# Residual block with quantized 3x3 convolutions: which engine subtracts the low plane of the first Winograd pair

## The chip, the cores and the metric

The kernel runs on one core of one Trainium2 chip. The metric is the device time of one execution in microseconds. Time before: 1493.2 us, the median of 3 runs (1492.6 to 1494.61).

## The reference, cut to what matters

```python
def _L0_conv_ref(x, w1, alpha1, gamma1, beta1, w2, alpha2, gamma2, beta2):   # x: 32 x 128 x 56 x 56, float32
    residual = x
    out = conv3x3_decomposed(x, lsq_quantize(w1, alpha1))    # 128 -> 128 channels, padding 1, weights of 3 bits
    out = jax.nn.relu(batchnorm(out, gamma1, beta1))         # mean and variance over all images and pixels
    out = conv3x3_decomposed(out, lsq_quantize(w2, alpha2))
    out = batchnorm(out, gamma2, beta2)
    out = jax.nn.relu(out + residual)
    return out
```

## The kernel before, in words

The 128 channels lie on the partitions, and one image is one *step* g: 32 steps of the first convolution (phase 1, weights `w1T`), then 32 of the second (phase 2, `w2T`), since the batch statistics of a phase need all its images. A last stage adds the residual `x`, applies ReLU and stores; there only VectorE (L821), ScalarE (L576) and transfers work. Ten images fit on chip (`slots`); the others go out to `conv1_spill` and `conv2_spill` and come back.

In a step the 56 rows of an image are computed in two ways. Rows 0 to 35 go through a Winograd transform down the columns: nine tiles of four rows need six transformed *planes* of nine rows each, taken as three *pairs* (`PAIRS`). Rows 36 to 55, the *direct* rows, take all nine taps. TensorE reads float32 values as two parts, a *high plane* rounded to fp32r and a *low plane*, the rest, so every tap is two matmuls. The planes come about like this:

- `make_qp` and `make_v` (VectorE, L619 to L639) make the combinations `q_rows` (L622, recorded at L606) and `p_rows` (L623) of the image, and of these the six planes in `v_rows`: pair 0 by L629 and L630, pair 1 by two instructions recorded at L606, pair 2 by L639.
- `hi_pairs` (ScalarE, L457) rounds the three pairs into `v_hi`, each as soon as `v_ready` says that its pair stands; `hi_direct` (L462) does it for the direct rows into `d_hi`.
- The low planes are the difference, `v_lo` = `v_rows` - `v_hi`: pair 0 by VectorE (`lo_of_pair`, L643, counted in `lo_ready`), pairs 1 and 2 by GpSimd (`lo_of_pairs`, L418, counted in `pool_lo_ready`, two a step: `PLO = 2`). The direct rows' low plane `d_lo` is VectorE's (`lo_direct`, L648), also counted in `lo_ready`, so `LO = 2`.

TensorE (`convolve`) runs `products` for the six planes k = 0 to 5, six matmuls each at L855, into six PSUM banks, and then three `chunk`s of direct rows, 54 matmuls at L875. It waits for the low plane of pair 0 at k = 0, of pair 1 at k = 2, of pair 2 at k = 4, and for `d_lo` ahead of the first chunk. ScalarE copies two of the six banks out (L470) and VectorE adds the rest up (`first_difference` to `rows_out`, L659 to L692); these additions have an operand in PSUM.

All engines run programs written out by hand, and work in order; semaphores tie them together. VectorE's `step` makes the planes of image g + 1 while TensorE is at image g: `make_qp(g + 1)`, `lo_direct(g)`, `make_v(g + 1)`, the two differences of image g, then `lo_of_pair(g + 1, 0)`, then the sums and rows of image g and the totals (L697). Only at the start of a phase is there no image ahead: `first_planes` makes the planes of the first image alone, and TensorE waits for them. `make_v` writes `v_rows` anew, so it waits for the low planes of the image before: `pool_lo_ready` at L633 and L636. SyncE's queue loads the first residual images of the last stage into buffers that lie over the planes; `load_residual(2)` (L372) waits for the last low planes.

Of the kernel before, what the change touches and what calls it, by code (L numbers as in the profile page):

```python
# [6 lines left out]
F32 = mybir.dt.float32  # L7
F32R = mybir.dt.float32r
BF16 = mybir.dt.bfloat16
ALU = mybir.AluOpType  # L10
# [17 lines left out]
def residual_block(nc, x, w1, alpha1, gamma1, beta1, w2, alpha2, gamma2, beta2, out):  # L28
# [14 lines left out]
    PAIRS = M // 2  # L43
# [33 lines left out]
    with ExitStack() as ctx:  # L77
# [3 lines left out]
        def sem(name):  # L81
            return ctx.enter_context(nc.semaphore(name))
# [69 lines left out]
        hi_ready = sem("hi_ready")  # L152
        lo_ready = sem("lo_ready")
        pool_lo_ready = sem("pool_lo_ready")
# [18 lines left out]


        HI = PAIRS + 1
        LO = 2
        PLO = 2
        SR = 6
        RR = 4

# [18 lines left out]
        def rows_of(ap):  # L199
            return ap.rearrange("c (r w) -> c r w", w=W)  # L200

        def window(plane, r0, r1):
            at = LEAD + r0 * PITCH
            return plane[:, at:at + (r1 - r0) * PITCH].rearrange("c (r w) -> c r w", w=PITCH)[:, :, 0:W]
# [17 lines left out]
        def pair_window(half, k):  # L222
            return window(v_plane[half], 2 * k * TILES, 2 * (k + 1) * TILES)

        def pair_rows(k):
            return rows_of(v_rows[:, 2 * k * N:2 * (k + 1) * N])
# [52 lines left out]
        def _(sp):  # L279
# [75 lines left out]
            def load_residual(j):  # L355
                sp.dma_start(xbuf[j % XBUFS], xi[FINAL[j][1]]).then_inc(res_landed[j % XBUFS], 16)
# [5 lines left out]
            last_step = STEPS - 1  # L362
# [4 lines left out]
            sp.wait_ge(v_ready, STEPS * PAIRS)  # L367
            load_residual(1)

            sp.wait_ge(lo_ready, last_step * LO + 1)  # L370
            sp.wait_ge(pool_lo_ready, STEPS * PLO)
            load_residual(2)  # L372

# [25 lines left out]
        @block.gpsimd  # L399
        def _(pool):  # L400
            nc.gpsimd.memset(minus_half[:, :], -0.5).then_inc(half_ready, 1)
            nc.gpsimd.memset(ident[:, :], 0.0).then_inc(ident_zeroed, 1)
            pool.wait_ge(ident_zeroed, 1)
            nc.gpsimd.affine_select(out=ident[:, :], in_=ident[:, :], compare_op=ALU.not_equal, fill=1.0, base=0,  # L404
                                    pattern=[[-1, C]], channel_multiplier=1).then_inc(ident_ready, 1)

            for plane in (*v_plane, *d_plane):
                nc.gpsimd.memset(plane[:, 0:LEAD].bitcast(F32), 0.0).then_inc(pads_ready, 1)
                rows = (plane.shape[1] - LEAD) // PITCH
                nc.gpsimd.memset(plane[:, LEAD:LEAD + rows * PITCH].rearrange("c (r w) -> c r w", w=PITCH)  # L410
                                 [:, :, W:PITCH].bitcast(F32), 0.0).then_inc(pads_ready, 1)
            for plane in d_plane:
                nc.gpsimd.memset(plane[:, D_PLANE - 1:D_PLANE].bitcast(F32), 0.0).then_inc(pads_ready, 1)

            def lo_of_pairs(g):
                for k in (1, 2):
                    pool.wait_ge(hi_ready, g * HI + (k + 1))  # L417
                    nc.gpsimd.tensor_tensor(pair_window(1, k), pair_rows(k), pair_window(0, k).bitcast(F32),  # L418
                                            ALU.subtract).then_inc(pool_lo_ready, 1)

            pool.wait_ge(half_ready, 1)
            for k in range(2):
                with pool.Fori(k * IMAGES, (k + 1) * IMAGES) as g:  # L423
                    lo_of_pairs(g)
                pool.wait_ge(var_ready, k + 1)
                nc.gpsimd.tensor_tensor(tiny[:, 1:2], tiny[:, 0:1], minus_half[:, :], ALU.pow).then_inc(powed, 1)
# [157 lines left out]
        def _(dve):  # L584
# [20 lines left out]
            def stt(out, in0, scalar, in1):  # L605
                return nc.vector.scalar_tensor_tensor(out=out, in0=in0, scalar=scalar, in1=in1,  # L606
                                                      op0=ALU.mult, op1=ALU.add)

            def at_least(semaphore, count):
                if not (isinstance(count, int) and count == 0):  # L610
                    dve.wait_ge(semaphore, count)

            def q_of(j, n=1):
                return q_rows[:, :].rearrange("c (i f) -> c i f", f=4 * W)[:, :, j * W:(j + n) * W]

            def p_of(j):
                return p_rows[:, :].rearrange("c (i f) -> c i f", f=2 * W)[:, :, j * W:(j + 1) * W]
# [8 lines left out]
            def make_v(g):  # L626
                v = [rows_of(v_rows[:, k * N:(k + 1) * N]) for k in range(M)]
                dve.wait_ge(qp_ready, g * 2 + 1)
                nc.vector.tensor_tensor(v[0], q_of(2), q_of(1), ALU.add)  # L629
                nc.vector.tensor_tensor(v[1], q_of(2), q_of(1), ALU.subtract).then_inc(v_ready, 1)  # L630
                dve.wait_ge(qp_ready, g * 2 + 2)
                if not (isinstance(g, int) and g == 0):
                    dve.wait_ge(pool_lo_ready, g * PLO - 1)  # L633
                stt(v[2], p_of(0), 2.0, p_of(1))
                stt(v[3], p_of(0), -2.0, p_of(1)).then_inc(v_ready, 1)
                at_least(pool_lo_ready, g * PLO)  # L636
                both = v_rows[:, 4 * N:6 * N].rearrange("c (two r w) -> c r two w", two=2, w=W)
                q4 = q_rows[:, :].rearrange("c (i four w) -> c i four w", four=4, w=W)
                nc.vector.tensor_tensor(both, q4[:, :, 2:4, :], q4[:, :, 0:2, :], ALU.subtract).then_inc(v_ready, 1)  # L639

            def lo_of_pair(g, k):
                dve.wait_ge(hi_ready, g * HI + (k + 1))
                nc.vector.tensor_tensor(pair_window(1, k), pair_rows(k), pair_window(0, k).bitcast(F32),  # L643
                                        ALU.subtract).then_inc(lo_ready, 1)

            def lo_direct(g, p):
                dve.wait_ge(hi_ready, g * HI + HI)
# [20 lines left out]
            def second_sum(g):  # L668

                dve.wait_ge(sums_ready, g * SR + 3)  # L670
                nc.vector.tensor_tensor(m4, rows_of(m3[:, :]), m4, ALU.add).then_inc(sums_ready, 1)
# [35 lines left out]
            def step(g, p, b, phase, first=False, input_ready=None):  # L707
                if input_ready is not None:
                    input_ready()
                    make_qp(g + 1, p + 1)  # L710
                lo_direct(g, p)
                if input_ready is not None:
                    make_v(g + 1)
                first_difference(g)
                second_difference(g)
                if input_ready is not None:
                    lo_of_pair(g + 1, 0)
                second_sum(g)
                rows_out(g, p, b)
                if first:  # L720
                    find_shift(g, phase)
                else:
                    add_totals(g - 1, 1 - b, phase)
# [36 lines left out]
            def first_planes(g, p):  # L760
                make_qp(g, p)
                make_v(g)
                lo_of_pair(g, 0)

            dve.wait_ge(w_landed[0], 16)
            link(clip_taps(0))
# [60 lines left out]
        def _(pe):  # L827
# [8 lines left out]
            def products(g, w):  # L836
                first_step = isinstance(g, int) and g == 0
                for k in range(M):
                    if k == 0:
                        pe.wait_ge(lo_ready, g * LO + 1)  # L840
                        if not first_step:
                            pe.wait_ge(m_copied, g * 2 - 1)
                    if k == 2:
                        pe.wait_ge(pool_lo_ready, g * PLO + 1)
                    if k == 4:
                        pe.wait_ge(pool_lo_ready, g * PLO + 2)
                    if not first_step:

                        if k in (1, 2, 3):
                            pe.wait_ge(sums_ready, g * SR - (0, 4, 1, 0)[k])  # L850
                        if k in (4, 5):
                            pe.wait_ge(rows_ready, g * RR - (k - 4))
                    for kw in range(3):
                        for half in range(2):
                            last = nc.tensor.matmul(bank_run(M_BANK[k], TILES),  # L855
                                                    w[:, M_WEIGHT[k] + kw, :],
                                                    run(v_plane[half], k * TILES, (k + 1) * TILES, kw - 1),
                                                    start=(kw == 0 and half == 0), stop=(kw == 2 and half == 1))
                    last.then_inc(m_done, 1)
# [4 lines left out]
            def chunk(g, j, w):  # L864
                if j == 0:
                    pe.wait_ge(lo_ready, g * LO + LO)
                    if not (isinstance(g, int) and g == 0):
# [58 lines left out]
```

## Time and profile before

| | |
|---|---|
| median of 3 runs | 1493.2 us |
| the profiled execution | 1492.18 us, of which the span of the page is 1490.3 us |
| TensorE matmuls (PE) | 1134.6 us busy, 76% of the span, 5802 matmuls |
| VectorE (DVE) | 1128.4 us, 76% |
| ScalarE (ACT) | 854.7 us, 57% |
| GpSimd (POOL) | 298.5 us, 20% |
| mean granted TensorE clock | 0.889 |

The span is that of the slowest core, here the only one, from its first to its last instruction; the execution's own time holds 1.9 us more around it. A busy share is a mean over three stages with different limits: the first two phases lie between about 24 us and 1187 us, the last stage after them has no matmul. In a timeline each row is an instruction, or several alike in a row that are merged (x2, x3); in square brackets stands how long its engine was idle ahead of it, and what ended that. The duration of a row contains the time in which an instruction that has been issued can't go on.

### The profile page before, as it was taken

How to read it: one execution, taken by the hardware profiler on the slowest of the kernel's cores; microseconds unless marked ns; L12 is line 12 of the kernel's file. 1: busy time of each engine (PE TensorE's matmuls, PEld its weight loads, DVE VectorE, ACT ScalarE, POOL GpSimd, SP SyncE). 2: the span in 40 equal slices, each digit the busy share in tenths (PEclk: the TensorE clock that was granted, in tenths of full speed). 3: DMA queues.
4: the chain of work that ended last, by engine and by line, in shares of the span. 5: the costliest groups of instructions: out<-in, count | busy, mean ns of one | idle time of the engine just before them, and what ended most of it. 6: DMA issues, size and time to landing. Idle time of an engine off the chain costs nothing.

```text
span 1490.3 us, 18967 instructions
## 1 busy us (share of the span) xinstructions
PE 1134.6 (76%) x5802; PEld 1031.6 (69%) x5802; DVE 1128.4 (76%) x1626; ACT 854.7 (57%) x1263; POOL 298.5 (20%) x147
## 2 busy tenths in 40 slices
PE   3999999999999999599999999999999600000000
PEld 2998999999999999499999999999999600000000
DVE  7998888888888885798888888888888452322324
ACT  3555555555665554677777777777777352222234
POOL 3222222222222221322222222222222000000000
PEclk9999999999999999799999999999999855555555
DMA  4354555444442210022244555444230699999999
GB/s 164 135 197 151 193 188 195 190 172 172 172 179 108 101 43 0 1 87 87 86 172 183 194 188 195 188 172 172 86 129 33 231 414 431 430 429 429 430 430 408
DMA packets 28101, 296.88 MB, mean 199 GB/s; under 512 B 3888, under 2 KB 3888, under 8 KB 4784
## 3 DMA queue, kind: packets, MB, share of 16 engines
q1 hardware_dynamic: 22608, 245.25, 41.7%
q10 hardware_dynamic: 5472, 51.38, 8.1%
q8 instruction: 9, 0.15, 0.0%
q14 instruction: 12, 0.10, 0.0%
HBM read 174.59 MB, written 122.03 MB: 199 GB/s over the span
## 4 chain that ended last, share of the span: by engine, by line
issue 65%; DMA 17%; POOL 14%; DVE 1%; ACT 1%; POOLq 1%; ACTq 0%; DVEq 0%
POOL v_lo L418 14%; DMA slots<-conv_spill 11%; DMA out<-slots 4%; DMA xbuf<-in_x 3%; DVE slots L821 1%; ACT slots L576 1%; POOLq L423 0%; POOLq L417 0%; POOLq L77 0%; POOLq L418 0%; ACTq L580 0%; DVE tiny L748 0%; DVE affine L750 0%; DVE affine L751 0%; POOL ident L404 0%
## 5 line engine op out<-in xcount | busy, mean ns | idle before, releaser
L418 POOL TENSOR_TENSOR v_lo<-v_rows,v_hi 128x1008 fp32r<-128x1008 f32 x128 | 296.2, 2334 | 831.2 <-ACT v_hi L457 831.2
L875 PE MATMUL conv_psum<-d_hi,w1T 128*128 128x398 f32 (+2 forms) x864 | 284.6, 333 | 0.0
L875 PE MATMUL conv_psum<-d_hi,w2T 128*128 128x398 f32 (+2 forms) x864 | 284.6, 333 | 0.0
L875 PE MATMUL conv_psum<-d_lo,w1T 128*128 128x398 f32 (+2 forms) x864 | 283.3, 332 | 0.0
L875 PE MATMUL conv_psum<-d_lo,w2T 128*128 128x398 f32 (+2 forms) x864 | 283.3, 332 | 0.0
L855 PE MATMUL conv_psum<-v_hi,w2T 128*128 128x512 f32 x576 | 227.9, 396 | 18.3 <-DVE v_lo L643 18.3
L855 PE MATMUL conv_psum<-v_hi,w1T 128*128 128x512 f32 x576 | 229.2, 398 | 10.4 <-DVE v_lo L643 5.5
L488 ACT ACTIVATE squares<-slots,minus_shift 128x1008 bf16 (+3 forms) x192 | 225.0, 1172 | 8.4 <-ACT squares L488 2.9
L855 PE MATMUL conv_psum<-v_lo,w1T 128*128 128x512 f32 x576 | 229.2, 398 | 0.0
L855 PE MATMUL conv_psum<-v_lo,w2T 128*128 128x512 f32 x576 | 228.2, 396 | 0.0
L821 DVE SCALAR_TENSOR_TENSOR slots<-slots,affine,xbuf 128x3136 f32<-128x3136 f32 (+1 forms) x30 | 97.4, 3265 | 151.1 <-DMA slots<-conv_spill 146.9
L576 ACT ACTIVATE slots<-slots,affine 128x3136 f32<-128x3136 f32 (+1 forms) x34 | 93.6, 2754 | 202.8 <-DVE slots L821 202.0
L476 ACT ACTIVATE slots<-conv_psum 128x392 f32 (+3 forms) x192 | 91.5, 476 | 194.9 <-PE conv_psum L875 194.9
L457 ACT CAST v_hi<-v_rows 128x1008 fp32r<-128x1008 f32 x192 | 185.9, 1029 | 9.6 <-DVE v_rows L630 6.5
L648 DVE TENSOR_TENSOR d_lo<-slots,d_hi 128x1176 fp32r<-128x1176 f32 x64 | 88.6, 1385 | 125.1 <-ACT d_hi L462 125.1
L875 PEld LDWEIGHTS conv_psum<-d_lo,w1T 128*128 128x128 f32 x864 | 162.8, 188 | 1.3
L875 PEld LDWEIGHTS conv_psum<-d_lo,w2T 128*128 128x128 f32 x864 | 162.8, 188 | 1.3
L875 PEld LDWEIGHTS conv_psum<-d_hi,w2T 128*128 128x128 f32 x864 | 162.4, 188 | 1.4
L875 PEld LDWEIGHTS conv_psum<-d_hi,w1T 128*128 128x128 f32 x864 | 162.4, 188 | 1.3
L462 ACT CAST d_hi<-slots 128x1176 fp32r (+1 forms) x64 | 75.5, 1180 | 131.4 <-PE conv_psum L875 131.4
L606 DVE SCALAR_TENSOR_TENSOR q_rows<-slots 128x2016 f32 (+1 forms) x64 | 144.2, 2253 | 4.2 <-ACT slots L494 4.2
L855 PEld LDWEIGHTS conv_psum<-v_hi,w2T 128*128 128x128 f32 x576 | 109.1, 189 | 42.2 <-DVE v_lo L643 18.5
(75 smaller groups left out, 1509.0 us busy)
## 6 DMA issues: line engine op xcount, KB each, us to landing
conv_spill<-slots SPq DMA_DIRECT2D x44, 1568.0 KB, 6.1
slots<-conv_spill SPq DMA_DIRECT2D x44, 1568.0 KB, 10.9
slots<-in_x SPq DMA_DIRECT2D x31, 1568.0 KB, 8.9
out<-slots ACTq DMA_DIRECT2D x30, 1568.0 KB, 11.5
xbuf<-in_x SPq DMA_DIRECT2D x28, 1568.0 KB, 52.1
xbuf_w<-in_x SPq DMA_DIRECT2D x4, 1568.0 KB, 51.9
out<-slots ACTq DMA_DIRECT2D x4, 784.0 KB, 10.8
slots<-in_L_conv_w SPq DMA_DIRECT2D x2, 576.0 KB, 9.8
```

The lines of the kernel that those rows point to most:

```text
L418: nc.gpsimd.tensor_tensor(pair_window(1, k), pair_rows(k), pair_window(0, k).bitcast(F32), ALU.subtract).then_inc(pool_lo_ready, 1)
L457: nc.scalar.copy(pair_window(0, k), pair_rows(k)).then_inc(hi_ready, 1)
L462: nc.scalar.copy(window(d_plane[0], 0, D_ROWS), rows_of(slot(p + SLOTS, WINO - 1))).then_inc(hi_ready, 1)
L476: nc.scalar.activation(rows_of(slot(p + SLOTS, r0, r1)), bank_rows(CHUNK_BANK[j], r1 - r0), ACT.Identity, accum_out=sums[b][:, col:col + 1 ...
L488: nc.scalar.activation(squares[:, 0:(r1 - r0) * W], slot(p + SLOTS, r0, r1), ACT.Square, bias=minus_shift[:, phase:phase + 1], accum_out=s ...
L576: nc.scalar.activation(z, z, ACT.Relu, bias=affine[:, 1, 1:2]).then_inc(final_ready, 1)
L606: return nc.vector.scalar_tensor_tensor(out=out, in0=in0, scalar=scalar, in1=in1, op0=ALU.mult, op1=ALU.add)
L648: nc.vector.tensor_tensor(window(d_plane[1], 0, D_ROWS), rows_of(slot(p, WINO - 1)), window(d_plane[0], 0, D_ROWS).bitcast(F32), ALU.subtr ...
L821: nc.vector.scalar_tensor_tensor(out=z, in0=z, scalar=affine[:, 1, 0:1], in1=xbuf[b][:, r0 * W:r1 * W], op0=ALU.mult, op1=ALU.add).then_in ...
L855: last = nc.tensor.matmul(bank_run(M_BANK[k], TILES), w[:, M_WEIGHT[k] + kw, :], run(v_plane[half], k * TILES, (k + 1) * TILES, kw - 1), s ...
L875: last = nc.tensor.matmul(bank_run(CHUNK_BANK[j], r1 - r0), w[:, kh * 3 + kw, :], run(d_plane[half], r0 - WINO + 1, r1 - WINO + 1, kw - 1) ...
```

## The change

GpSimd subtracts all three pairs of a step, in the order 0, 1, 2; VectorE's `lo_of_pair` is gone, and `lo_ready` counts the direct rows alone. TensorE's three waits in `products`, VectorE's waits ahead of writing `v_rows` and SyncE's wait are numbered anew; for pair 0 `make_v` has a wait that was not needed while VectorE made that plane itself.

```diff
@@ -173,8 +173,8 @@
         HI = PAIRS + 1
-        LO = 2
-        PLO = 2
+        LO = 1
+        PLO = 3
@@ -367,7 +367,6 @@
             load_residual(1)
 
-            sp.wait_ge(lo_ready, last_step * LO + 1)
             sp.wait_ge(pool_lo_ready, STEPS * PLO)
             load_residual(2)
@@ -413,7 +412,7 @@
             def lo_of_pairs(g):
-                for k in (1, 2):
+                for k in range(PAIRS):
                     pool.wait_ge(hi_ready, g * HI + (k + 1))
                     nc.gpsimd.tensor_tensor(pair_window(1, k), pair_rows(k), pair_window(0, k).bitcast(F32),
                                             ALU.subtract).then_inc(pool_lo_ready, 1)
@@ -626,6 +625,8 @@
                 dve.wait_ge(qp_ready, g * 2 + 1)
+                if not (isinstance(g, int) and g == 0):
+                    dve.wait_ge(pool_lo_ready, g * PLO - 2)
                 nc.vector.tensor_tensor(v[0], q_of(2), q_of(1), ALU.add)
@@ -637,11 +638,6 @@
-            def lo_of_pair(g, k):
-                dve.wait_ge(hi_ready, g * HI + (k + 1))
-                nc.vector.tensor_tensor(pair_window(1, k), pair_rows(k), pair_window(0, k).bitcast(F32),
-                                        ALU.subtract).then_inc(lo_ready, 1)
@@ -713,8 +709,6 @@
                 second_difference(g)
-                if input_ready is not None:
-                    lo_of_pair(g + 1, 0)
                 second_sum(g)
@@ -760,7 +754,6 @@
             def first_planes(g, p):
                 make_qp(g, p)
                 make_v(g)
-                lo_of_pair(g, 0)
@@ -837,13 +830,13 @@
                     if k == 0:
-                        pe.wait_ge(lo_ready, g * LO + 1)
+                        pe.wait_ge(pool_lo_ready, g * PLO + 1)
                     if k == 2:
-                        pe.wait_ge(pool_lo_ready, g * PLO + 1)
+                        pe.wait_ge(pool_lo_ready, g * PLO + 2)
                     if k == 4:
-                        pe.wait_ge(pool_lo_ready, g * PLO + 2)
+                        pe.wait_ge(pool_lo_ready, g * PLO + 3)
```

VectorE at the start of phase 1, from the last plane of image 0 to the first planes of image 1, before (semaphores in square brackets: `hi_ready` is ScalarE's, `pool_lo_ready` GpSimd's, `x_landed` a transfer's):

```order
L639 TENSOR_TENSOR v_rows<-q_rows 128x9x2x56
L643 TENSOR_TENSOR v_lo<-v_rows,v_hi 128x18x56 [waits hi_ready]
L606 SCALAR_TENSOR_TENSOR q_rows<-slots 128x2016 [waits v_ready,x_landed1]
L623 TENSOR_TENSOR p_rows<-slots 128x1008
L648 TENSOR_TENSOR d_lo<-slots,d_hi 128x21x56 [waits hi_ready]
L629 TENSOR_TENSOR v_rows<-q_rows 128x504 [waits qp_ready]
L630 TENSOR_TENSOR v_rows<-q_rows 128x504
L606 SCALAR_TENSOR_TENSOR v_rows<-p_rows 128x504 [waits pool_lo_ready,qp_ready]
```

The same place of the change:

```order
L640 TENSOR_TENSOR v_rows<-q_rows 128x9x2x56
L605 SCALAR_TENSOR_TENSOR q_rows<-slots 128x2016 [waits v_ready,x_landed1]
L622 TENSOR_TENSOR p_rows<-slots 128x1008
L644 TENSOR_TENSOR d_lo<-slots,d_hi 128x21x56 [waits hi_ready]
L630 TENSOR_TENSOR v_rows<-q_rows 128x504 [waits pool_lo_ready,qp_ready]
L631 TENSOR_TENSOR v_rows<-q_rows 128x504
L605 SCALAR_TENSOR_TENSOR v_rows<-p_rows 128x504 [waits pool_lo_ready,qp_ready]
```

The subtraction is gone, and the first wait for GpSimd stands two instructions earlier, ahead of pair 0 of image 1. VectorE in the middle of a step, around the differences of image g, before:

```order
L660 TENSOR_TENSOR s<-m,conv_psum 128x504
L666 TENSOR_TENSOR conv_psum<-m,conv_psum 128x9x56 [waits m_done,m_copied]
L643 TENSOR_TENSOR v_lo<-v_rows,v_hi 128x18x56 [waits hi_ready]
L671 TENSOR_TENSOR conv_psum<-m,conv_psum 128x9x56 [waits sums_ready]
L678 SCALAR_TENSOR_TENSOR slots,sums<-conv_psum,d 128x9x56
```

The same place of the change:

```order
L656 TENSOR_TENSOR s<-m,conv_psum 128x504
L662 TENSOR_TENSOR conv_psum<-m,conv_psum 128x9x56 [waits m_done,m_copied]
L667 TENSOR_TENSOR conv_psum<-m,conv_psum 128x9x56 [waits sums_ready]
L674 SCALAR_TENSOR_TENSOR slots,sums<-conv_psum,d 128x9x56
L674 SCALAR_TENSOR_TENSOR slots,sums<-conv_psum,s 128x9x56 [waits sums_ready]
```

The sums of image g follow the differences at once, and nothing of image g + 1 lies between them.

## Rows read from the trace of the kernel before

**Rows 1.** The page, busy tenths in 40 slices of the span.
```profile
PE   3999999999999999599999999999999600000000
...
PEclk9999999999999999799999999999999855555555
DMA  4354555444442210022244555444230699999999
```

**Rows 2.** Waits of TensorE: total us, times, longest us.
```profile
PE conv_psum L855 <- DVE v_lo L643: 23.8, 2, 18.3
...
PE conv_psum L855 <- POOL v_lo L418: 2.4, 1, 2.4
```

**Rows 3.** One stretch: length, busy PE, PEld, DVE, ACT, POOL, PEclk, DMA share, GB/s.
```profile
140.00:540.00 400.00, 400.00 (x2047) 363.99 (x2046) 350.86 (x548) 234.26 (x412) 101.23 (x46) 1.00 0.43 161
```

**Rows 4.** Groups by line and shape: busy us, mean ns, idle time before.
```profile
L418 POOL TENSOR_TENSOR v_lo<-v_rows,v_hi 128x1008 fp32r<-128x1008 f32 x128 | 296.2, 2334 | 831.2 <-ACT v_hi L457 831.2
...
L648 DVE TENSOR_TENSOR d_lo<-slots,d_hi 128x1176 fp32r<-128x1176 f32 x64 | 88.6, 1385 | 125.1 <-ACT d_hi L462 125.1
...
L643 DVE TENSOR_TENSOR v_lo<-v_rows,v_hi 128x1008 fp32r<-128x1008 f32 x64 | 82.4, 1287 | 3.8 <-ACT v_hi L457 2.1
```

**Rows 5.** Timeline of one step of phase 1, all engines (start, duration).
```profile
394.29 1.21 DVE L643 TENSOR_TENSOR v_lo<-v_rows,v_hi 128x1008 fp32r<-128x1008 f32 x1
395.27 4.40 POOL L418 TENSOR_TENSOR v_lo<-v_rows,v_hi 128x1008 fp32r<-128x1008 f32 x2 [13.25 <-ACT v_hi L457]
399.67 2.25 DVE L606 SCALAR_TENSOR_TENSOR q_rows<-slots 128x2016 f32 x1
403.37 0.39 PE L855 MATMUL conv_psum<-v_hi,w1T 128*128 128x512 f32 x1
405.05 1.39 DVE L648 TENSOR_TENSOR d_lo<-slots,d_hi 128x1176 fp32r<-128x1176 f32 x1 [2.00 <-ACT d_hi L462]
```

**Rows 6.** Timeline of the start of phase 1.
```profile
20.49 1.03 ACT L457 CAST v_hi<-v_rows 128x1008 fp32r<-128x1008 f32 x1 [0.27 <-DVE v_rows L630]
22.79 8.87 POOL L418 TENSOR_TENSOR v_lo<-v_rows,v_hi 128x1008 fp32r<-128x1008 f32 x1 [20.80 <-ACT v_hi L457]
24.03 0.77 PE L855 MATMUL conv_psum<-v_hi,w1T 128*128 128x512 f32 x1 [5.50 <-DVE v_lo L643]
25.97 1.20 DVE L623 TENSOR_TENSOR p_rows<-slots 128x1008 f32<-128x1008 f32 x1
27.09 1.38 DVE L648 TENSOR_TENSOR d_lo<-slots,d_hi 128x1176 fp32r<-128x1176 f32 x1
28.97 0.68 DVE L630 TENSOR_TENSOR v_rows<-q_rows 128x504 f32<-128x504 f32 x1
31.62 2.13 POOL L418 TENSOR_TENSOR v_lo<-v_rows,v_hi 128x1008 fp32r<-128x1008 f32 x1
38.95 0.35 PE L875 MATMUL conv_psum<-d_hi,w1T 128*128 128x398 f32 x1
```

**Rows 7.** Timeline of the start of phase 2.
```profile
611.63 1.03 ACT L457 CAST v_hi<-v_rows 128x1008 fp32r<-128x1008 f32 x1 [3.46 <-DVE v_rows L630]
612.70 1.20 DVE L639 TENSOR_TENSOR v_rows<-q_rows 128x1008 f32<-128x1008 f32 x1
613.82 1.20 DVE L643 TENSOR_TENSOR v_lo<-v_rows,v_hi 128x1008 fp32r<-128x1008 f32 x1
615.07 0.79 PE L855 MATMUL conv_psum<-v_hi,w2T 128*128 128x512 f32 x1 [18.30 <-DVE v_lo L643]
617.02 4.28 POOL L418 TENSOR_TENSOR v_lo<-v_rows,v_hi 128x1008 fp32r<-128x1008 f32 x1
619.19 3.17 DVE L623 TENSOR_TENSOR p_rows<-slots 128x1008 f32<-128x1008 f32 x1
625.48 0.35 PE L875 MATMUL conv_psum<-d_hi,w2T 128*128 128x398 f32 x1
```

**Rows 8.** SyncE's own waits (total us, times, longest us), the third residual load.
```profile
SPq L371 <- POOL v_lo L418: 7.0, 1, 7.0
```

## The prediction

> **What bounds the kernel now.** I read the slices of the page first [rows 1]: for the two phases TensorE is busy in every slice and its granted clock is full but for the slices where a phase begins; after them it has nothing to do and the transfers are at 90% and more. So each phase is bound by TensorE and the last stage by transfers. The busy time of 140 to 540 us says it sharper [rows 3]: TensorE is busy for 400.00 of 400.00 us, VectorE for 350.86, GpSimd for 101.23. TensorE's waits [rows 2] then show where VectorE or GpSimd is on its path at all: it waited for the plane that is moved, L643, twice only (23.8 us together, the longer one, 18.3 us, at the start of phase 2), and once for a plane of GpSimd (2.4 us). These are the two starts of a phase, where no image is ahead. The change must therefore be priced at three places: in the 62 steps that are made ahead, at the start of phase 1 and at the start of phase 2.
>
> **In the steps that are made ahead: nothing.** The subtraction takes GpSimd longer than VectorE: 2.33 us in the mean against 1.29 us [rows 4]. VectorE loses 64 instructions of 1.29 us, 82 us, but it was not what TensorE waited for, so the 82 us buy nothing. What has to be seen is whether GpSimd is late. In the step shown [rows 5] the high plane of pair 0 stands at 394.3 us, when L643 starts, and TensorE begins the next image at 403.37 us. GpSimd's two subtractions took 4.40 us, so three back to back take 6.6: pair 0 is ready at 396.5, pair 1 at 398.7, pair 2 at 400.9. TensorE has 6.9 us to spare at pair 0, and more at the pairs that it reads later. A cost hides in VectorE: without L643 it reaches the totals and `q_rows` some 1.2 us earlier, at about 398.5 us instead of 399.67, while GpSimd is still at it. Operations of the two that both read two operands of SBUF do hold each other up: `p_rows` at 619.19 us took 3.17 us instead of 1.20, while GpSimd's subtraction, issued at 617.02, took 4.28 us instead of 2.13 [rows 6, 7]. So one of them waits some 2.2 us a step. If it is GpSimd, pair 2 is ready at 403.1 us, before TensorE even starts the image; if it is `q_rows`, VectorE still has it and `p_rows` done at about 404.3, and it sat idle until 405.05 for `d_hi` anyway (2.00 us here, 125.1 us over 64 steps [rows 4, 5]). The added wait in `make_v` comes after `d_lo`, at about 406.4, for a plane that was ready ten microseconds before. Covered on both sides, hence 0; were this cover gone, one microsecond a step would be 62 us.
>
> **At the start of phase 1: +1.7 us.** Pair 0's high plane ends at 20.49 + 1.03 = 21.5 us [rows 6], so GpSimd gets its first subtraction at about 21.6 instead of 22.79. But its first one took 8.87 us before, the second 2.13: 6.7 us went before it began to work. I see two readings. Either VectorE held it off, whose two-operand work runs without a gap until 28.97 + 0.68 = 29.65 us; or the first execution has a cost of its own. The rows speak for the second: at 25.97 us VectorE went from `q_rows` to `p_rows` untouched while GpSimd's subtraction was out, and at 619.19 the same `p_rows` let GpSimd in first [rows 6, 7]. A subtraction that was ready to run would have got in. The cost then lies between 28.97 - 22.79 = 6.2 us and 8.87 - 2.13 = 6.7 us, and it falls on pair 0 now: low plane at 21.6 + 6.2 + 2.1 = 29.9 to 21.6 + 8.87 = 30.5 us, where VectorE's stood at about 24. TensorE's first product goes from 24.03 to some 30.2 us. Most of the 6.2 us comes back: before, TensorE ran twelve products and stopped until 31.72 us for pair 1 (the 2.4 us [rows 2]), and its 36 products ended at 38.95. Now pairs 1 and 2 follow 2.2 us apart, ahead of TensorE, which runs through. What 36 products cost from a standstill without a stop is seen in phase 2: 615.07 to 625.48, 10.41 us [rows 7]. 30.2 + 10.4 = 40.6, that is +1.7 against 38.95, with 1.4 and 2.0 by the two ends. Bounds: if it was the port, GpSimd gets it when VectorE runs out of work, which is now after `d_lo`, 1.1 us earlier without L643 (27.4 us), and pair 0 stands at 29.5, so +1.0; if the products take as long as before without their stop, 14.92 - 2.45 = 12.5 us, +4.0. VectorE meanwhile waits at the new wait of `make_v`, some 3 us, and behind it stand image 1's planes and the rows of image 0. It waited 2.1 us two instructions later before, L643 of image 1 is gone behind it, and TensorE wants image 1 only when the three chunks of image 0 are done, so I put that at nothing.
>
> The Trainium skill, GPSIMD Engine Reference, section Instruction dispatch, says that the first call of a freshly loaded GpSimd kernel pays about 6 us to bring its code in. This trace's 8.87 us agree in kind; by that figure pair 0 would stand at about 29.7 us (an estimate), and the term would be +1.3 instead of +1.7.
>
> **At the start of phase 2: +1.0 us.** The code has run by then. Pair 0's high plane ends at 611.63 + 1.03 = 612.66 us, and with the lag of a signal the subtraction comes just after VectorE has begun L639 at 612.70 [rows 7]. GpSimd then starts when L639 is done, at 613.85, as L643 did, and needs 2.15 us instead of 1.20: TensorE starts at 616.1 instead of 615.07. Bounds: 0, if GpSimd slips in ahead of L639 (ready at 614.9), and +1.1. Pair 2 comes at about 622.5, if `q_rows`, which wants in at 617, goes ahead of it; TensorE needs it about 7.5 us after its start, at 623.6. That is close, and nothing is lost.
>
> **The last stage: nothing of its own.** It hangs on the end of phase 2 and moves with it. `load_residual(2)` waits for GpSimd's last plane [rows 8], which comes 1.2 us later; the buffer is read some 35 us after that, and SyncE's queue waits next for TensorE, which is later in any case. SyncE's dropped wait ended earlier than the one that stays.
>
> **The sum**: 0 + 1.7 + 1.0 + 0 = +2.7 us. From the profiled execution's own 1492.18 us this is 1494.9; that execution lay 1.0 us below the median of the runs shown, 1493.2, so the forecast for the median is 1495.9 us, 0.18% more. About 0.2%, 3.0 us, is what a measurement of this kernel can tell from no change.
>
> **The rivals.**
> *Slower: VectorE keeps GpSimd out at the start of phase 2.* If a run of two-operand work does shut GpSimd out (the reading that I set aside), then pair 2 of image 32, asked for at 618, waits until VectorE stops by itself, at the last instruction of `make_v` for image 33, which waits for that very plane: some 7.3 us of `q_rows`, `p_rows`, `d_lo` and four planes, until 625.3. The plane stands at 627.4, TensorE stops from 623.6 on: +3.9 us, besides +1.0 for pair 0 and +1.0 at phase 1. The sum is +5.9, 1499.1 us. It decides once the shut-out lasts more than 1.1 us over my 622.5. For it: the 8.87 us. Against it: 619.19 [rows 7].
> *Faster: the 6.7 us don't come back.* If they came from how VectorE's work happened to lie, and GpSimd gets in when L639 ends at 22.7 us, pair 0 stands at 24.85, the stop for pair 1 goes, and the products end at 24.9 + 10.4 = 35.3, 3.6 us sooner. With +1.0 at phase 2: 1490.6 us. Nothing in the rows shows GpSimd getting in there, and VectorE's next work is at hand.
> *Much slower: the steps lose their cover.* If GpSimd's three planes hold up the totals, `q_rows` and `p_rows` one after the other, 6.6 us a step, where VectorE has some 2.1 us of idle time and 1.2 us freed, it falls 3.3 us behind each step, and over 62 steps that is up to 205 us, 1698 us. It decides above 3.3 us a step. Against it: GpSimd's time is up after 6.6 us, while VectorE works on PSUM operands for 4.2 of them (395.5 to 399.67 us [rows 5]).
>
> **How the numbers follow.** My forecast 0.75, the shut-out 0.10, the early start 0.07, the lost cover 0.03, something smaller that I don't see 0.05. The forecast with its bounds reaches from +1.0 (the port at phase 1, nothing at phase 2) to +5.1 (the slow pace at phase 1, 1.1 at phase 2), from the median 1494.2 to 1498.3 us. The three runs before lay up to 1.4 us from their median; some of that goes below, where more of the chance lies. The range is 1493.3 to 1498.4 us. It leaves out the three rivals, 0.20. Slower by over 0.2% are the shut-out, the lost cover and somewhat over a third of the forecast: 0.40. Within 0.2%: the rest of the forecast and most of the early start, 0.55. Faster: 0.05.
>
> **What would show it.** Right: in the changed profile TensorE's first product of phase 1 at about 30 us and its first chunk at about 40.6, with no wait for GpSimd between; the first subtraction again some 8.9 us long and issued at 21.6; TensorE's start in phase 2 some 2.7 us later than 615.07, of which 1.0 is its own; 400 of 400 us busy in the steps. Wrong: any wait of TensorE for a low plane in a step made ahead, a second wait at the start of phase 2, or a first subtraction of 2 us.

## The result

The changed kernel takes 1489.42 us (median of 10 runs, 1489.11 to 1491.32) against 1492.9 us for the kernel before, run beside it (10 runs, 1492.13 to 1495.18): a ratio of 0.9977 with a 95% interval of 0.9969 to 0.9985. It is faster by 3.5 us, where 2.7 us more was forecast, with a range of 1493.3 to 1498.4 us: the sign was wrong, and the time lies below the range. The profiled execution took 1489.2 us, with a span of 1487.4 us: 2.9 us less than the span before. The medians lie 3.5 us apart and these two executions 2.9 or 3.0, and single executions of one kernel differ by more than that, as told at the end.

**After, waits of TensorE** (total us, times, longest us), answering to [rows 2]:

```profile
PE conv_psum L848 <- POOL v_lo L417: 25.5, 2, 19.2
```

There are two waits for a low plane, one at the start of each phase, now both for GpSimd (25.5 - 19.2 = 6.3 us and 19.2 us). The third one of before, 2.4 us for pair 1, is gone.

**After, start of phase 1** (start, duration), answering to [rows 6]:

```profile
20.50 1.03 ACT L456 CAST v_hi<-v_rows 128x1008 fp32r<-128x1008 f32 x1 [0.27 <-DVE v_rows L631]
21.57 1.20 DVE L640 TENSOR_TENSOR v_rows<-q_rows 128x1008 f32<-128x1008 f32 x1
21.62 3.14 POOL L417 TENSOR_TENSOR v_lo<-v_rows,v_hi 128x1008 fp32r<-128x1008 f32 x1 [19.63 <-ACT v_hi L456]
22.88 4.00 DVE L605 SCALAR_TENSOR_TENSOR q_rows<-slots 128x2016 f32<-128x2016 f32 x1
24.90 0.77 PE L848 MATMUL conv_psum<-v_hi,w1T 128*128 128x512 f32 x1 [6.36 <-POOL v_lo L417]
26.80 3.18 DVE L622 TENSOR_TENSOR p_rows<-slots 128x1008 f32<-128x1008 f32 x1
29.90 3.32 DVE L644 TENSOR_TENSOR d_lo<-slots,d_hi 128x1176 fp32r<-128x1176 f32 x1
35.19 0.35 PE L868 MATMUL conv_psum<-d_hi,w1T 128*128 128x398 f32 x1
```

GpSimd's first subtraction takes 3.14 us instead of 8.87: it waits until L640 is done at 22.77 us and then works for its 2.13. TensorE starts at 24.90 instead of 24.03, does not stop, and is through its 36 products at 35.19 instead of 38.95 us, where the first chunk begins: 3.76 us earlier. Now it is VectorE that waits: `q_rows`, `p_rows` and `d_lo` each contain about 2 us in which GpSimd's subtraction is at work (4.00, 3.18 and 3.32 us instead of 2.25, 1.20 and 1.38).

The stop alone was 2.45 us. Most of the rest is TensorE's clock, here before and after (columns of [rows 3]):

```profile
32.50:34.50 2.00, 2.00 (x6) 1.52 (x6) 2.00 (x2) 0.30 (x1) 1.25 (x1) 0.50 0.00 0
```

```profile
32.50:34.50 2.00, 2.00 (x10) 1.62 (x9) 2.00 (x4) 0.05 (x1) 0.00 (x0) 1.00 0.00 0
```

Behind the stop the granted clock was 0.50 (1.2 GHz), where the changed kernel, which does not stop, has 1.00 (2.4 GHz); the first slice of [rows 1] still shows a 9 there. So the 24 products behind the stop took 7.23 us (31.72 to 38.95) before, and the same 24 now take 5.56 (29.63 to 35.19): 1.67 us. Of the 0.87 us by which TensorE starts later, 0.51 come back in the first twelve products (4.73 us instead of 5.24: now they begin 0.43 us apart until 28.9 us and 0.23 from there on, before all twelve at 0.43). Together that is 2.45 + 1.67 + 0.51 - 0.87 = 3.76 us. The kernels of experiments 1, 4 and 6 below also stop there, and their granted clock falls to 0.50 behind it as well; in the others TensorE does not stop for pair 1, and its clock does not fall there.

**After, start of phase 2**, answering to [rows 7]:

```profile
608.94 1.20 DVE L640 TENSOR_TENSOR v_rows<-q_rows 128x1008 f32<-128x1008 f32 x1
608.98 3.15 POOL L417 TENSOR_TENSOR v_lo<-v_rows,v_hi 128x1008 fp32r<-128x1008 f32 x1 [9.10 <-ACT v_hi L456]
612.18 0.80 PE L848 MATMUL conv_psum<-v_hi,w2T 128*128 128x512 f32 x1 [19.16 <-POOL v_lo L417]
622.39 0.35 PE L868 MATMUL conv_psum<-d_hi,w2T 128*128 128x398 f32 x1
```

From the start of L640 to TensorE's first product it is now 612.18 - 608.94 = 3.24 us, before 615.07 - 612.70 = 2.37: the start costs 0.87 us more. The sum is -3.76 + 0.87 = -2.89 us, which is the difference of the spans (2.9).

**After, one stretch of phase 1** (columns of [rows 3]) and a step in it:

```profile
140.00:540.00 400.00, 400.00 (x2053) 364.68 (x2053) 373.12 (x527) 231.71 (x408) 187.76 (x69) 1.00 0.43 161
```

```profile
394.83 2.25 DVE L605 SCALAR_TENSOR_TENSOR q_rows<-slots 128x2016 f32 x1
397.00 3.15 DVE L622 TENSOR_TENSOR p_rows<-slots 128x1008 f32 x1
401.30 1.38 DVE L644 TENSOR_TENSOR d_lo<-slots,d_hi 128x1176 fp32r<-128x1176 f32 x1 [1.15 <-ACT d_hi L461]
```

TensorE is busy for 400.00 of 400.00 us as before. VectorE has lost a subtraction a step and still shows more busy time (373.12 us against 350.86), because the time in which GpSimd holds it up counts as busy: `p_rows` takes 3.15 us here and in most steps, instead of 1.20. VectorE is still idle for 1.15 us before `d_lo`, so nothing of it reaches TensorE.

### The profile page after: what moved, and what is told of

It reads as the page before. It is cut to its first block, busy times and chain, and to the rows that moved or that the text cites. A ratio compares the mean times of both kernels' runs of the same rounds, so it can differ in the third digit from the quotient of the medians.

```text
span 1487.4 us, 19123 instructions
## 1 busy us (share of the span) xinstructions
PE 1132.5 (76%) x5802; PEld 1030.2 (69%) x5802; DVE 1171.4 (79%) x1562; ACT 855.2 (57%) x1263; POOL 500.9 (34%) x211
## 4 chain that ended last, share of the span: by engine, by line
issue 51%; POOL 28%; DMA 17%; DVE 1%; ACT 1%; POOLq 1%; ACTq 0%; DVEq 0%
POOL v_lo L417 28%; DMA slots<-conv_spill 11%; DMA out<-slots 4%; DMA xbuf<-in_x 3%; DVE slots L814 1%; ACT slots L575 1%; POOLq L422 1%; POOLq L416 0%; POOLq L77 0%; POOLq L417 0%; ACTq L579 0%; DVE affine L745 0%; DVE tiny L742 0%; DVE affine L744 0%; POOL ident L403 0%
## 5 line engine op out<-in xcount | busy, mean ns | idle before, releaser
L417 POOL TENSOR_TENSOR v_lo<-v_rows,v_hi 128x1008 fp32r<-128x1008 f32 x192 | 498.6, 2626 | 628.2 <-ACT v_hi L456 628.2
L848 PE MATMUL conv_psum<-v_hi,w2T 128*128 128x512 f32 x576 | 227.8, 395 | 19.2 <-POOL v_lo L417 19.2
L605 DVE SCALAR_TENSOR_TENSOR q_rows<-slots 128x2016 f32 (+1 forms) x64 | 178.8, 2794 | 5.5 <-ACT slots L493 5.3
L622 DVE TENSOR_TENSOR p_rows<-slots 128x1008 f32 (+1 forms) x64 | 153.1, 2393 | 0.0
```

The source lines that it names most:

```text
L622: nc.vector.tensor_tensor(p_rows[:, :].rearrange("c (i f) -> c i f", f=2 * W), two_of_four(p, 0, 2), two_of_four(p, 0, 0), ALU.subtract).t ...
L848: last = nc.tensor.matmul(bank_run(M_BANK[k], TILES), w[:, M_WEIGHT[k] + kw, :], run(v_plane[half], k * TILES, (k + 1) * TILES, kw - 1), s ...
```

## The experiments

The question is where the 6.7 us in GpSimd's first subtraction came from. Theory A: VectorE's two-operand work, issued without a gap, kept GpSimd out. Theory B, the prediction's: the first execution has a cost of its own. Each experiment is compared with the kernel before, run beside it, and read in its own trace.

**1. A small GpSimd subtraction early (e1_warm).** From the kernel before:

```diff
...
+            nc.gpsimd.memset(warm_in[:, :], 0.0).then_inc(warm_ready, 1)
+            pool.wait_ge(warm_ready, 1)
+            nc.gpsimd.tensor_tensor(warm_out[:, :], warm_in[:, :], warm_in[:, :], ALU.subtract)
             pool.wait_ge(half_ready, 1)
```

> The kernel before, with one small GpSimd subtraction (64 elements a partition) on a scratch tile before the first wait for a high plane, so that the 8.87 us subtraction is no longer GpSimd's first. Theory A (the two-operand work of VectorE, issued without a gap, holds GpSimd out): the subtraction issued at about 22.8 us again takes about 8.9 us, TensorE again stops 2.4 us ahead of pair 1, the time is that of the kernel before within 0.5 us. Theory B (GpSimd's first subtraction has a cost of its own, as the prediction had it): the cost falls on the early small one, the later one takes 2.1 to 3.3 us, the stop goes, and the time falls by some 4 us.

Measured: 1492.56 us, ratio 0.9999 (0.9990 to 1.0008). GpSimd in its timeline:

```profile
2.16 0.29 POOL L425 TENSOR_TENSOR warm_out<-warm_in 128x64 fp32r<-128x64 f32 x1
22.78 8.87 POOL L420 TENSOR_TENSOR v_lo<-v_rows,v_hi 128x1008 fp32r<-128x1008 f32 x1 [20.33 <-ACT v_hi L462]
```

The first subtraction of all takes 0.29 us and carries no 6 us; the later one, no longer the first, takes its 8.87 us again. TensorE stops for pair 1 as before, for 3.22 us. Theory B has fallen.

**2. A gap of 0.1 us in VectorE's run (e2_gap).** From the kernel before, in VectorE's `step`:

```diff
                     input_ready()
+                    if isinstance(g, int) and g == 0:
+                        dve.wait_ge(lo_ready, 1)
                     make_qp(g + 1, p + 1)
```

> The kernel before, with one wait more: in step 0 VectorE waits for its own L643 to be finished before it goes on to q_rows of image 1, so that its run of two-operand work has a gap of some 0.1 us at 23.9 us. Nothing else moves, pair 0 stays with VectorE. Theory A: GpSimd gets in at the gap, its first subtraction lasts 3.2 us instead of 8.9 and ends at about 26.0, TensorE does not stop for pair 1, the first chunk begins at about 34.5 instead of 38.95, and the time is 4.5 us less, about 1488.4 us, less than the changed kernel has. Theory B: the subtraction still takes 8.9 us, the time is unchanged.

Measured: 1488.19 us (median of 6 runs), ratio 0.9967 (0.9955 to 0.9979).

```profile
22.72 1.20 DVE L643 TENSOR_TENSOR v_lo<-v_rows,v_hi 128x1008 fp32r<-128x1008 f32 x1
22.83 3.12 POOL L418 TENSOR_TENSOR v_lo<-v_rows,v_hi 128x1008 fp32r<-128x1008 f32 x1 [20.84 <-ACT v_hi L457]
24.01 4.06 DVE L606 SCALAR_TENSOR_TENSOR q_rows<-slots 128x2016 f32<-128x2016 f32 x1
34.99 0.35 PE L877 MATMUL conv_psum<-d_hi,w1T 128*128 128x398 f32 x1
```

L643 ends at 23.92 and `q_rows` comes at 24.01, 0.09 us later; in the kernel before it came 0.08 us ahead of that end. That is enough: 8.87 us become 3.12, TensorE does not stop, and the first chunk begins at 34.99 us. Nothing was moved from VectorE to GpSimd here. So the gain of the change is the gap, and the kernel before with one wait more has it without the loss at phase 2: TensorE waits 18.3 us there, as before, and not 19.2. By these two places it is ahead of the changed kernel too, by some 1.1 us; the times don't settle that, as the intervals of 0.9967 and 0.9977 overlap.

**3. and 4. The same gap later (e5_gap_mid, e6_gap_late).** Ahead of `p_rows`, or behind `d_lo`:

```diff
+                if isinstance(g, int) and g == 1:
+                    dve.wait_ge(qp_ready, g * 2 + 1)
                 nc.vector.tensor_tensor(p_rows[:, :].rearrange("c (i f) -> c i f", f=2 * W), two_of_four(p, 0, 2),
```

```diff
                 lo_direct(g, p)
+                if isinstance(g, int) and g == 0:
+                    dve.wait_ge(lo_ready, 2)
```

> The kernel before, with the short wait put one instruction later: in step 0 VectorE waits for q_rows of image 1 to be finished before p_rows, a gap of some 0.1 us at 26.1 us; L643 and q_rows follow each other without one. Theory A (a run without a gap keeps GpSimd out, the first gap lets it in): the first subtraction, issued at 22.8, gets in at 26.1 and ends at about 28.3, so it lasts about 5.5 us, between 3.2 with the gap at 23.9 and 8.9 without one; TensorE wants pair 1 at 29.3 and does not stop; the time is that of the run with the earlier gap within 0.7 us. Theory D (what matters is that VectorE waits once ahead of the whole run, or that q_rows comes later): the subtraction takes 8.9 us as before and the time is that of the kernel before.

> The kernel before, with the short wait still later: in step 0 VectorE waits for d_lo to be finished before it makes plane 0 of image 1, a gap at 28.5 us. Theory A: the first subtraction gets in there and ends at about 30.7 us, so it lasts about 7.9 us; TensorE stops for pair 1 some 1 us less than the 2.4 of before, and the time is up to 1 us less than that of the kernel before, the smallest of the three gaps. Theory D: 8.9 us and no difference.

Measured: 0.9973 (0.9964 to 0.9982) with the middle gap, 0.9983 (0.9974 to 0.9993) with the late one. First the middle one, then the late one:

```profile
22.79 5.29 POOL L418 TENSOR_TENSOR v_lo<-v_rows,v_hi 128x1008 fp32r<-128x1008 f32 x1 [20.80 <-ACT v_hi L457]
26.08 3.06 DVE L625 TENSOR_TENSOR p_rows<-slots 128x1008 f32<-128x1008 f32 x1
```

```profile
22.83 7.68 POOL L418 TENSOR_TENSOR v_lo<-v_rows,v_hi 128x1008 fp32r<-128x1008 f32 x1 [20.84 <-ACT v_hi L457]
28.53 2.52 DVE L629 TENSOR_TENSOR v_rows<-q_rows 128x504 f32<-128x504 f32 x1
30.56 0.50 PE L857 MATMUL conv_psum<-v_hi,w1T 128*128 128x512 f32 x1 [1.83 <-POOL v_lo L418]
```

The subtraction ends some 2 us after the gap, wherever the gap is: it lasts 3.12, 5.29, 7.68 and, without one, 8.87 us. Theory D has fallen: with the middle gap `q_rows` comes at 23.79 us as before, and GpSimd still gets in early. With that gap TensorE does not stop, and the first chunk begins at 35.20 us. With the late gap TensorE still stops, 1.83 us instead of 2.45 (some 1.4 were expected), and the first chunk begins at 37.81 us, 1.1 earlier than before. The times agree less well. The median with the middle gap, 1489.88 us, was not within the 0.7 us of experiment 2 that were expected (1488.19, other runs), and with the late gap it fell by 2.5 us (1491.17 against 1493.63 for the kernel before beside it) where up to 1 us was expected. For the late gap the clock can account for that: the profiled executions of the late gap and of the kernel before, in both of which it fell at this stop and not at the later one told of at the end, took 1491.17 and 1492.18 us, 1.0 us apart.

**5. The change with the gap closed (e3_nogap).** From the changed kernel, in `first_planes`:

```diff
...
                 make_v(g)
+                if g == 0:
+                    dve.wait_ge(hi_ready, 1)
+                    nc.vector.tensor_tensor(rows_of(filler[:, :]), pair_rows(0), pair_window(0, 0).bitcast(F32),
+                                            ALU.subtract)
```

> The changed kernel, with one VectorE subtraction of the form of L643 more at the start of phase 1 (pair 0 of image 0 once more, into a scratch area), right behind the last plane of image 0, so that VectorE's two-operand work runs without the gap of 0.1 us that it has there now (22.77 to 22.88 us). Theory A in its narrow form (a GpSimd request that comes in the middle of such a run waits until the run has a gap): GpSimd's pair 0, issued at 21.6, ends at about 29.6, TensorE starts at about 29.6 instead of 24.90, the first chunk begins at about 40.0 instead of 35.19, the time is 4.8 us more than the changed kernel's, about 1494.2 us. Theory C (the two take turns at every instruction, whoever waits goes next): GpSimd gets in at 22.7 as before, TensorE starts at 24.9, and the time is that of the changed kernel within 0.5 us.

Measured: 1495.11 us, ratio 1.0017 (1.0008 to 1.0026).

```profile
21.62 8.81 POOL L418 TENSOR_TENSOR v_lo<-v_rows,v_hi 128x1008 fp32r<-128x1008 f32 x1 [19.63 <-ACT v_hi L457]
22.69 1.20 DVE L760 TENSOR_TENSOR filler<-v_rows,v_hi 128x1008 f32<-128x1008 f32 x1
27.09 1.38 DVE L645 TENSOR_TENSOR d_lo<-slots,d_hi 128x1176 fp32r<-128x1176 f32 x1
30.58 0.77 PE L853 MATMUL conv_psum<-v_hi,w1T 128*128 128x512 f32 x1 [12.04 <-POOL v_lo L418]
```

GpSimd's pair 0 is kept out until VectorE's run ends with `d_lo` at 28.47, and TensorE starts at 30.58, 5.7 us later than in the changed kernel. The expectation said 29.6 and left out that the filler itself lengthens the run by 1.1 us. The first chunk comes at 41.81 us, where 40.0 was expected. Theory C, turns at every instruction, has fallen for this place.

**6. The change in the steps alone (e7_steps_only).** From the changed kernel: at both phases VectorE makes pair 0 of the first image and counts it in `pool_lo_ready`, and GpSimd waits for that count there and begins with pair 1.

```diff
...
+                lo_of_pairs(k * IMAGES, (1, 2))
-                with pool.Fori(k * IMAGES, (k + 1) * IMAGES) as g:
+                with pool.Fori(k * IMAGES + 1, (k + 1) * IMAGES) as g:
...
+                if g in (0, IMAGES):
+                    dve.wait_ge(hi_ready, g * HI + 1)
+                    nc.vector.tensor_tensor(pair_window(1, 0), pair_rows(0), pair_window(0, 0).bitcast(F32),
+                                            ALU.subtract).then_inc(pool_lo_ready, 1)
```

> The change in the 62 steps that are made ahead and nowhere else: pair 0 of the first image of each phase is VectorE's again (L643 of before), all other pairs 0 are GpSimd's. If the moved subtractions are worth nothing there, as the prediction had it, the time is that of the kernel before within 0.5 us, the first subtraction of GpSimd ends again at about 31.7 us, and TensorE is busy for 400 of 400 us from 140 to 540 us. If the steps did give something, the time lies between the kernel before and the changed one.

Measured: 1492.56 us against 1493.63, ratio 0.9994 (0.9984 to 1.0003). The medians are 1.1 us apart, more than the 0.5 that were expected, but the interval does not tell that from no difference.

```profile
140.00:540.00 400.00, 400.00 (x2049) 364.00 (x2048) 372.27 (x526) 234.01 (x411) 168.95 (x69) 1.00 0.42 161
```

```profile
24.05 7.64 POOL L419 TENSOR_TENSOR v_lo<-v_rows,v_hi 128x1008 fp32r<-128x1008 f32 x1 [22.06 <-DVE v_lo L762]
```

Here GpSimd's first subtraction is issued later, in the middle of `q_rows`, and ends at 31.69 us, before at 31.66. No gain of the 62 moved subtractions is to be seen, as forecast; the trace of the change itself says so more closely, as told below.

**7. Phase 2's first plane back to VectorE (e4_phase2_first).** The edit of 6 for image 32 alone.

> The changed kernel, with pair 0 of the first image of phase 2 made by VectorE again, as in the kernel before; all other planes stay with GpSimd. If the loss at the start of phase 2 is GpSimd's longer subtraction alone, TensorE's start there comes 8.0 us after VectorE's q_rows of that image instead of 8.9, and the time is 0.9 us less than the changed kernel's, about 1488.5 us. If something else sets it (a late q_rows, ScalarE), the time stays.

Measured: 1490.06 us, ratio 0.9977 (0.9968 to 0.9986), the same ratio as the change has. The 0.9 us expected are not to be seen in the time, but they are in the trace:

```profile
603.04 2.26 DVE L609 SCALAR_TENSOR_TENSOR q_rows<-slots 128x2016 f32<-128x2016 f32 x1 [2.18 <-ACT slots L497]
611.08 0.80 PE L856 MATMUL conv_psum<-v_hi,w2T 128*128 128x512 f32 x1 [18.30 <-DVE v_lo L763]
```

TensorE's start comes at 611.08 us, 8.04 us after VectorE's `q_rows` of that image at 603.04, as in the kernel before (615.07 - 607.03), against 612.18 - 603.27 = 8.91 in the changed one. The 0.87 us are GpSimd's longer subtraction.

**8. The changed kernel again (e8_after_again).**

> The changed kernel unaltered, beside the other runs on the same chip. About 0.9977 of the kernel before; some 1 us slower than the kernel before with the short wait at 23.9 us has been.

Measured: 1489.54 us, ratio 0.9978 (0.9969 to 0.9987).

## Why the prediction was wrong, by its own steps

- *The steps made ahead, 0.* It held. TensorE is busy for 400.00 of 400.00 us, and from the first chunk of phase 1 to the wait at the start of phase 2 it took (615.07 - 18.30) - 38.95 = 557.82 us before and (612.18 - 19.16) - 35.19 = 557.83 after. From the first chunk of phase 2 to the last stage it took 1187.53 - 625.48 = 562.05 us before and 1184.65 - 622.39 = 562.26 after. The text had one of the two engines wait; in the step shown both do, GpSimd's pair 2 for `q_rows` and then `p_rows` for pair 2, and the idle time before `d_lo` takes it up.
- *The start of phase 1, +1.7 us.* Measured -3.76. The step that failed is the choice between two readings of the 8.87 us: "The rows speak for the second". They did not. The argument was that GpSimd got in between `q_rows` and `p_rows` at 619.19 us, so that a subtraction ready to run would have got in at 25.97 too. Experiments 1 to 5 show that it was ready and was kept out, for 6.7 us, and that it gets in at the first gap. And with the right reading the forecast would still have missed: its bound for that case, +1.0, let VectorE run on from L639 to `q_rows` without a gap. In the changed kernel `q_rows` waits for a signal of the instruction directly ahead of it (`v_ready`, counted up at the end of L640), which takes 0.1 us; before, L643 stood between the two and covered that. Experiment 5, which closes the gap, is within 1 us of the time forecast, which is luck: it got there by keeping GpSimd out, not by a cost of a first execution.
- *The rule on the first call.* The Trainium skill, GPSIMD Engine Reference, section Instruction dispatch, was cited as in kind with the 8.87 us. No run here shows such a cost: the first subtraction took 0.29 us in experiment 1, and 3.14 in the changed kernel, of which 1.0 was L640's.
- *The 36 products, 10.4 us without a stop.* Measured 35.19 - 24.90 = 10.29.
- *The start of phase 2, +1.0 us.* Measured +0.87. GpSimd came behind L640, as forecast.
- *The last stage, nothing of its own.* From VectorE's first sum to the end of the span it took 1490.3 - 1187.53 = 302.8 us before and 1487.4 - 1184.65 = 302.8 after.
- *The rivals.* The one called "the 6.7 us don't come back" came about: it had pair 0 at 24.85, the products done at 35.3 and 1490.6 us; measured are 24.76, 35.19 and 1489.42. It got a chance of 0.07, with "VectorE's next work is at hand" as the reason; the wait ahead of that work was in the order of the change, as `v_ready`, and was read as one already met.

What is shown: at the start of phase 1 GpSimd's first subtraction, issued while VectorE is in a run of two-operand work, waits for the first gap in it, in all nine kernels. That it asked first did not help: before, it was issued at 22.79 us and `q_rows` began at 23.80. The Trainium skill, SBUF — State Buffer, section Who interferes with whom, says that a VectorE instruction with two inputs in SBUF contends with a GpSimd instruction that reads SBUF, and that what they share is an exclusive lock; that `p_rows` grows from 1.20 to 3.15 us and more when a subtraction of 2.13 us goes first agrees with that. What stays open: why the two take turns without a gap in other places (`q_rows`, then GpSimd, then `p_rows` at 397.00 us and, before, at 619.19). In all of those GpSimd's instruction stood right behind one of its own; whether that decides was not tried.

## What to carry to other kernels

When a GpSimd instruction shows several times its usual duration, look at what VectorE does meanwhile: a run of instructions with two operands in SBUF, each beginning before the last one's end, can keep it out to the end of the run, as it did here for 6.7 us, and a wait of 0.1 us in it gave here what moving 64 instructions gave. A short stop of TensorE can cost more than it lasts, where the granted clock falls behind it: here 2.45 us and 1.67 more. Price a moved instruction also by the gap that it leaves or closes, which means reading which waits behind it are already met and which not yet. And of two readings of an odd row, the one that rests on another place of the trace has to be checked for what differs between the two places.

## What had not been expected of the hardware

Runs of one kernel lie in groups (the changed kernel: six at 1489.1 to 1489.6 and five at 1491.0 to 1491.9 us in experiment 8). The traces of one execution of either group show where they part. At the second transpose of weights TensorE stops for 2.41 us. Afterwards its granted clock was at 1.00 (2.4 GHz) in the changed kernel's profile, and at 0.50 (1.2 GHz) in that of experiment 8, the same program (stretch 118.5 to 120.5 us, columns of [rows 3]):

```profile
118.50:120.50 2.00, 2.00 (x9) 1.64 (x10) 1.02 (x1) 1.69 (x4) 0.00 (x0) 1.00 0.00 0
```

```profile
118.50:120.50 2.00, 1.84 (x4) 1.49 (x5) 0.80 (x1) 1.59 (x4) 0.00 (x0) 0.50 0.00 0
```

Eight products began in the one stretch, 0.23 us apart, and four in the other, 0.43 apart; from ScalarE's `d_hi` of that step to the next it was 18.26 us in the first execution and 19.63 in the second. Whether the clock falls at that stop differs from one execution to the next: it did in six of the ten profiled here. So a comparison of single executions is uncertain by 1.5 us and more, and the differences above were read at one place of the trace each. Even there the clock is in it: in these two executions of one program the first chunk began at 35.19 and at 35.41 us.
